# Attention A: the first unit's score rows placed by 0/1 matmuls, the second batch's projections moved beside the first unit's scores

### Which function is being tuned?

```
x = x + attn_a(layernorm(x))      # 2 batches x 1024 tokens x 128; 16 heads of 8, causal, ALiBi, softmax
x = x + moe(layernorm(x))         # 8 experts, top 2
x = x + attn_b(layernorm(x))      # shifted windows of 64, 8 heads of 16
x = x + moe(layernorm(x))
# attn_a: q, k, v = heads(x @ W_query), heads(x @ W_key), heads(x @ W_value)
#         w = softmax((mask(q k^T) + alibi) / sqrt(8));  out = (w v) @ W_proj + b_proj
```

### Which lines change?

The second batch's normalisation, projections and splitting move into unit 0's S1. Both halves of a batch are now normalised together. The q and k rows of the first two pairs of batch 0 are no longer loaded from DRAM: a 0/1 matrix times each of the three parts places them in PSUM, and ScalarE or VectorE copies them to `stacked_k_q`. The other pairs still go through DRAM, in other groups and at other places in SyncE's order. V and Q/K projections take their PSUM banks from the two rings that the scores use.

```diff
 def attention_order():
-    order = []
+    order = [("STATS", 0, 0), ("NORMALISE", 0, 0), ("XT", 0, 0), ("XT", 0, 1), ("STATS", 1, 0),
+             ("QK", 0, 0), ("QK", 0, 1), ("MID", 0, 0), ("MID", 0, 1), ("QK", 0, 2), ("QK", 0, 3),
+             ("ROWS1", 0, 0), ("ROWS2", 0, 0), ("ROWS1", 0, 1), ("ROWS2", 0, 1),
+             ("MID", 0, 2), ("MID", 0, 3), ("NORMALISE", 1, 0)]
+    beside = {0: [("ROWS2", 0, 2), ("ROWS2", 0, 3)], 1: [("ROWS2", 0, 4), ("ROWS2", 0, 5)],
+              3: [("V", 0, 0), ("V", 0, 1)], 6: [("XT", 1, 0), ("XT", 1, 1)], HALF_SCORES + 3: [("MAX", 0, 0)],
+              10: [("QK", 1, 0), ("QK", 1, 1), ("MID", 1, 0), ("MID", 1, 1)], 11: [("V", 1, 0), ("V", 1, 1)],
+              14: [("QK", 1, 2), ("QK", 1, 3), ("MID", 1, 2), ("MID", 1, 3)]}
     for r in range(N_SCORES):
         order.append(("S1", 0, r))
         if r == HALF_SCORES - 1:
             order.append(("JOIN", 0, 0))
-        if r == HALF_SCORES + 3:
-            order.append(("MAX", 0, 0))
+        order += beside.get(r, [])
...
+ROWS1 = [(0, 0, 0), (0, 0, 1)]
+ROWS2 = [(1, 0, 0), (1, 0, 1), (1, 1, 0), (0, 1, 0), (1, 1, 1), (0, 1, 1)]
...
@@ SyncE
             store_parts(0, 0)
-            load_rows(0, first, 0, s_rows[0][0])
             store_parts(0, 1)
-            load_rows(0, first, 1, s_rows[0][1])
-            for half in range(2):
-                load_rows(0, rest, half, s_rows[0][2])
-            for half in range(2):
-                store_parts(1, half)
+            load_group(0, slice(2, 4), s_rows[0][0])
             for n in range(2 * UNITS):
...
+                if n == 2:
+                    load_group(0, slice(4, A_PAIRS), s_rows[0][1])
+                if n == 4:
+                    store_parts(1, 0)
+                    store_parts(1, 1)
+                if n == 6:
+                    load_group(1, slice(0, 2), s_rows[1][0])
+                if n == 8:
+                    load_group(1, slice(2, A_PAIRS), s_rows[1][1])
...
@@ ScalarE
+            def rows_copy(n):
+                entry = ("ROWS2", 0, n)
+                s, half, l = ROWS2[n]
+                act.wait_ge(s_ring2, RING2[entry] + 1)
+                if n == 0:
+                    act.wait_ge(s_fixed, 16 * 4 * BATCH)
+                for g in range(2):
+                    rows = slice(ROW_TILE * g, ROW_TILE * g + PAIR_ROWS)
+                    ins = nc.scalar.copy(rows_of(s, half, l, rows), ps[rows, ring2_bank(entry), :])
+                    ins.then_inc(s_ring2_read if g else s_rows0, 1)
...
@@ VectorE
+            def rest_of(b, m):
+
+                n = 2 * BATCH * b + m
+                dve.wait_ge(s_part1, n + 1)
+                if n >= 2:
+                    dve.wait_ge(s_part3, n - 1)
+                nc.vector.tensor_tensor(rest_s[:, n % 2, :], ps[:, ring1_bank(("QK", b, m)), :], part_s[:, m % 2, m // 2, 0, :],
+                                        ALU.subtract).then_inc(s_ring1_read, 1)
...
@@ TensorE
+            def place_rows(bank, source):
+
+                s, half, l = source
+                pe.wait_ge(s_part3, 2 * half + s + 1)
+                pe.wait_ge(s_const, 48)
+                for n in range(PARTS):
+                    ins = nc.tensor.matmul(ps[:, bank, :], select_s[:, s, l, n, :], part_s[:, s, half, n, :],
+                                           start=n == 0, stop=n == PARTS - 1)
+                return ins
...
+                if u == 0 and r == 0:
                     pe.wait_ge(s_fixed, 16 * 4 * BATCH)
+                    pe.wait_ge(s_rows0, 2)
+                    pe.wait_ge(s_rows0_dve, 2)
+                    pe.wait_ge(s_ring1_read, RING1["ROWS1", 0, 1] + 1)
+                    pe.wait_ge(s_ring2_read, RING2["ROWS2", 0, 1] + 1)
+                if u == 0 and kind == "Y" and l == 0:
+                    pe.wait_ge(s_rows0, len(ROWS2))
+                    pe.wait_ge(s_ring2_read, RING2["ROWS2", 0, len(ROWS2) - 1] + 1)
```

More of the change, by code:

```diff
@@ L131 @@
 ORDER = attention_order()
-RING1 = {e: n for n, e in enumerate(e for e in ORDER if e[0] in ("S1", "CTX", "PROJECT"))}
+RING1 = {e: n for n, e in enumerate(e for e in ORDER if e[0] in ("QK", "ROWS1", "S1", "CTX", "PROJECT"))}
 RING2 = {e: n for n, e in enumerate(
     f for e in ORDER for f in ([("S2", e[1], 2 * e[2]), ("S2", e[1], 2 * e[2] + 1)] if e[0] == "S2" else [e])
-    if f[0] in ("S2", "MAX", "TURN"))}
+    if f[0] in ("XT", "ROWS2", "V", "S2", "MAX", "TURN"))}
 N_RING1, N_RING2 = len(RING1), len(RING2)
+ROWS1 = [(0, 0, 0), (0, 0, 1)]
+ROWS2 = [(1, 0, 0), (1, 0, 1), (1, 1, 0), (0, 1, 0), (1, 1, 1), (0, 1, 1)]
 EARLY = {2: "NORM", 6: "TURN", 8: "ROUTER", 12: "ROUTER_EXP", 19: "WEIGHTS"}
@@ L233, in build @@
         bproj_s = sb("bproj_s", [P, DIM])
[L234 to L238, removed]
+        stats = sb("stats", [P, 2 * QT, 6])
+        mv = sb("mean_var", [P, 2 * QT, 2])
+        var_eps = sb("var_eps", [P, 2 * QT])
+        minus_half = sb("minus_half", [P, 2 * QT])
+        rstd = sb("rstd", [P, 2 * QT])
         v_s = sb("v_ones", [P, BATCH * TILES, A_HEADS, VCOLS])
@@ L317, in build @@
         s_x = [sem(f"x_loaded_{c}") for c in range(QUADS)]
+        s_ident = sem("identity_loaded")
         s_const = sem("constants_loaded")
+        s_bproj = sem("projection_bias_loaded")
         s_wa = sem("attn_a_weights_loaded")
@@ L334, in build @@
         s_parts_out = [sem(f"parts_stored_{n}") for n in range(2 * BATCH)]
-        s_v_psum = sem("v_in_psum")
-        s_v = sem("v_ready")
         s_ones = sem("v_ones_set")
-        s_rows = [[sem(f"score_rows_loaded_{b}_{n}") for n in ("first_0", "first_1", "rest")] for b in range(BATCH)]
+        s_rows = [[sem(f"score_rows_loaded_{b}_{n}") for n in ("first", "rest")] for b in range(BATCH)]
         s_fixed = sem("fixed_rows_loaded")
+        s_rows0 = sem("first_rows_copied_by_act")
+        s_rows0_dve = sem("first_rows_copied_by_dve")
         s_ring1 = sem("dve_ring_filled")
@@ L442, in norm_steps @@
             chain.settle()
-            if g:
-                dve.wait_ge(s_std, g)
-            nc.vector.tensor_scalar_add(var_eps[:], mv[:, :, 1], EPS).then_inc(s_var, 1)
+            dve.wait_ge(s_std, norms_done(g) - 1)
+            nc.vector.tensor_scalar_add(var_eps[:, 0:QT], mv[:, 0:QT, 1], EPS).then_inc(s_var, 1)
             for _ in range(5):
                 yield
-            dve.wait_ge(s_std, g + 1)
-            if g:
-                dve.wait_ge(s_norm_t, g)
+            dve.wait_ge(s_std, norms_done(g))
+            if g > QUADS:
+                dve.wait_ge(s_norm_t, g - QUADS)
+            else:
+                dve.wait_ge(s_ring2, RING2["XT", 1, 1] + 1)
             for t in range(QT):
@@ L460, in norm_pool @@
         def norm_pool(pool, g):
[L462 to L465, removed]
+            pool.wait_ge(s_var, norms_done(g))
+            pool.wait_ge(s_normed, QT * g)
+            nc.gpsimd.tensor_tensor(rstd[:, 0:QT], var_eps[:, 0:QT], minus_half[:, 0:QT], ALU.pow).then_inc(s_std, 1)
         def norm_pe(pe, g, bank=MISC):
@@ L475, in norm_copy @@
             b, col = quad_cols(g % QUADS)
-            act.wait_ge(s_norm_t, g + 1)
+            act.wait_ge(s_norm_t, g - QUADS + 1)
             if r is not None:
@@ L481, in norm_copy @@
             nc.scalar.copy(xn_t[:, b, col:col + QCOLS], ps[:, bank, :]).then_inc(s_xt, 1)
-            if g < QUADS and g % 2:
-                nc.scalar.copy(xn_t[:, b, 0:ROLL], ps[:, MISC, QCOLS - ROLL:QCOLS]).then_inc(s_xt, 1)
         def ring1_bank(entry):
@@ L491, in ring2_bank, with rows_of @@
             return BANKS2[RING2[entry] % len(BANKS2)]
+        def rows_of(s, half, l, rows):
+            if s:
+                return k_rows[0][rows, l, half * QCOLS:(half + 1) * QCOLS]
+            return q_rows[0][rows, half, l, :]
         PARTS_OUT = 16 * 2 * PRODUCTS
@@ L546, in _ @@
             load_x(0)
-            sp.dma_start(ident_s[:], ident).then_inc(s_const, 16)
             load_x(1)
-            for n, w in enumerate((w_q, w_k, w_v, w_proj)):
+            sp.dma_start(ident_s[:], ident).then_inc(s_ident, 16)
+            for n, w in enumerate((w_q, w_k)):
                 sp.dma_start(wa[:, n, :], w).then_inc(s_wa, 16)
+            load_x(2)
+            load_x(3)
+            sp.dma_start(select_s[:], select).then_inc(s_const, 16)
+            for n, w in enumerate((w_v, w_proj)):
+                sp.dma_start(wa[:, 2 + n, :], w).then_inc(s_wa, 16)
             sp.dma_start(ident_b[:], ident_bf).then_inc(s_const, 16)
             sp.dma_start(causal_s[:], causal).then_inc(s_const, 16)
-            sp.dma_start(bproj_s[:], b_proj.partition_broadcast(P)).then_inc(s_wa, 16)
-            load_x(2)
-            load_x(3)
             for b in range(BATCH):
@@ L579, in load_rows, with load_group @@
                     sp.dma_start(q_rows[b][rows, half, pairs, :], q_parts[g]).then_inc(loaded, 16)
-            first, rest = slice(0, 2), slice(2, A_PAIRS)
+            def load_group(b, pairs, loaded):
+                for half in range(2):
```

(162 more changed lines are left out.)

25 lines of the change are left out of this document (9 added, 16 removed).

### Where does the old version spend its time?

One profiled execution on the slowest core, in us unless ns is written; L12 is line 12 of the kernel. 1 busy time (PEld: TensorE's weight loads), 2 busy tenths in 40 slices (PEclk: granted clock), 3 DMA queues, 4 the chain that ended last, 5 costly groups with the idle time before them and its releaser, 6 DMA issues. The chain is left out here.

```text
span 699.2 us, 10715 instructions
## 1 busy us (share of the span) xinstructions
PE 612.3 (88%) x3840; PEld 336.4 (48%) x3840; DVE 452.2 (65%) x849; ACT 348.3 (50%) x652; POOL 259.3 (37%) x301
## 2 busy tenths in 40 slices
PE   3554988888898888899999999988998999999997
PEld 1331332332333322267566666644566666666564
DVE  3458788878887876257657484557976774847432
ACT  1320777777777877734343343436644433435231
POOL 1320121321314343144754655530000746554553
PEclk9765899999999999999999999999989999999999
DMA  4589550000220020030302103000002011030400
GB/s 114 145 165 241 105 80 2 3 2 3 92 58 2 2 62 3 2 121 0 122 0 67 56 0 121 1 0 3 1 1 87 36 50 73 0 122 0 152 15 16
DMA packets 29685, 37.15 MB, mean 53 GB/s; under 512 B 4396, under 2 KB 24244, under 8 KB 29620
## 3 DMA queue, kind: packets, MB, share of 16 engines
q1 hardware_dynamic: 29632, 36.46, 19.1%
HBM read 28.78 MB, written 7.47 MB: 52 GB/s over the span
## 5 line engine op out<-in xcount | busy, mean ns | idle before, releaser
L696 POOL TENSOR_TENSOR hidden<-gated,wide_or_masked 128x512 f32<-128x512 f32 x128 | 166.6, 1306 | 171.2 <-DVE gated L1178 65.2
L971 DVE TENSOR_REDUCE tile_max<-ps 128x2 f32<-128x1024 f32 (+1 forms) x144 | 170.6, 1221 | 34.8 <-PE ps L1357 28.6
L781 ACT ACTIVATE probs<-ps 128x512 f32<-128x512 f32 (+1 forms) x320 | 155.3, 560 | 71.1 <-PE ps L1378 70.8
L1178 DVE SCALAR_TENSOR_TENSOR gated<-ps,bl_s,silu 128x512 f32<-128x512 f32 x128 | 95.8, 749 | 125.8 <-ACT silu L872 97.8
L872 ACT ACTIVATE silu<-ps,bl_s 128x512 f32<-128x512 f32 x128 | 88.1, 689 | 163.8 <-PE ps L1498 162.7
L1496 PE MATMUL ps<-xn_t_hi,w_lo 128*128 128x512 f32 x256 | 140.3, 548 | 1.1 <-DVE ctx_tok L995 0.7
L1508 PE MATMUL ps<-hidden,w_s 128*128 128x512 f32 x256 | 130.5, 594 | 0.0
L1378 PE MATMUL ps<-stacked_k_q 54*128 54x512 bf16 (+3 forms) x384 | 84.1, 339 | 24.0 <-ACT probs L781 16.8
L1498 PE MATMUL ps<-xn_t_hi,w_hi 128*128 128x512 f32 x256 | 100.8, 394 | 0.0
L1497 PE MATMUL ps<-xn_t_lo,w_hi 128*128 128x512 f32 x256 | 99.7, 390 | 0.0
L673 POOL TENSOR_SCALAR_AFFINE_SELECT probs<-probs 128x512 f32<-128x512 f32 x64 | 40.0, 637 | 126.5 <-ACT probs L781 126.5
(11 more groups left out here) (125 smaller groups left out, 617.5 us busy)
## 6 DMA issues: line engine op xcount, KB each, us to landing
wide_or_masked<-expert_weights SPq DMA_DIRECT2D x32, 512.0 KB, 5.4
qk_parts<-scratch SPq DMA_DIRECT2D x48, 128.0 KB, 2.7
stacked_k_q<-qk_parts SPq DMA_DIRECT2D x16, 288.0 KB, 9.3
scratch<-in_wl SPq DMA_DIRECT2D x1, 2048.0 KB, 9.8
stacked_k_q<-qk_parts SPq DMA_DIRECT2D x16, 96.0 KB, 2.6
w_s<-in_wl SPq DMA_DIRECT2D x2, 512.0 KB, 4.7
x_rolled<-in_x SPq DMA_DIRECT2D x2, 256.0 KB, 3.3
stacked_k_q<-max_t SPq DMA_DIRECT2D x32, 6.0 KB
```

What stands on the lines that cost most here:

```text
L696: nc.gpsimd.tensor_tensor(hidden[:, k % 3, :], gated[:, k % 2, :], ew_wide[f_index % 2][:, i // 2, :], ALU.mult).then_inc(s_hid, 1)
L781: nc.scalar.activation(probs[:, k % PROBS, h, 0:w], ps[:, ring2_bank(entry), 0:w], ACT.Exp, scale=A_SCALE).then_inc(s_ring2_read, 1)
L971: nc.vector.tensor_reduce(dst, src, AX.X, ALU.max, negate=True).then_inc(s_ring1_read, 1)
L1178: nc.vector.scalar_tensor_tensor(out=gated[:, k % 2, :], in0=ps[:, 2 * (k % 2) + 1, :], scalar=bl1_s[:, n, 2 + half:3 + half], in1=silu_s[ ...
```

### What were the times without the change?

| what | us |
|---|---|
| median of 3 runs (lowest, highest) | 701.88 (701.26, 701.95) |
| profiled execution, and its span | 700.97, 699.2 |
| busy in the span: TensorE, VectorE, ScalarE, GpSimd | 612.3, 452.2, 348.3, 259.3 |
| last values of the second batch copied (ScalarE, L753) | 44.14 |
| first S1 matmul of unit 0 (L1343) | 44.20 |
| first S2 matmul of unit 0 (L1378) | 70.15 |

### Faster or slower?

New time over old: 0.9771, so faster.

The changed kernel takes 686.06 us (median of 4 runs, 685.48 to 686.53), the kernel before 701.91 us beside it (701.26 to 703.28): 15.9 us less, a ratio of 0.9771 with a 95% interval of 0.9754 to 0.9789. The forecast was 693.0 us, 687.5 to 698.5, so the kernel is faster than the range allowed. The profiled execution took 685.48 us, its span is 683.8 us against 699.2 us before, so the traces have 15.4 us to explain.

What follows compares the result with a forecast made beforehand. VectorE's reductions of unit 0's 18 score tiles were taken to hold the second pass: some 18.5 us gained at their start, about 10 given back inside. The forecast was 701.9 less 8.9, 693.0 us, range 687.5 to 698.5.

Steps and rivals of the forecast that it cites:

- The first reduction near 27 instead of 45.65 us: Start of unit 0's first pass: the wait for second-batch preparation goes, so VectorE's first reduction gains some 18.5 us.
- The gaps inside the first pass: Unit 0's S1: inserted placements, projections, transposes and values make score tiles and VectorE wait, giving back about 10 us.
- The 8.9 us taken off in the forecast: Whole kernel: predicted net gain, subtracted from 701.9 to give 693.0 us.
- Nothing of the second pass can start before VectorE has reduced unit 0's 18 score tiles: Unit 0, first 70 us: those reductions hold the second pass; they should end near 58 instead of 66.4 us.
- Later units take their rows early enough, and their pace is not touched: Units after unit 0: rows from DRAM arrive in time, so everything behind simply shifts with the reductions' end.
- The way it could have been slower: S1 tiles: half-clock TensorE with float32 projections holds up most tiles 0.7 us more, 12 us, giving 705; slower chance 0.04.

### Why was the prediction wrong?

**Main cause.** Unit 0 of attention A first makes score tiles whose row maxima VectorE reduces (the first pass, S1), and then makes them again with these maxima for ScalarE's exp (the second pass, S2). This second pass starts 11.9 us earlier in the changed kernel (first exp at 58.85 instead of 70.79 us), and 11.7 of the 15.4 us between the profiles are there at the end of attention A. Two things held that start, and each had to go: SyncE's queue, in which 24 stores of the second batch stood ahead of the first row maxima, and the first pass, which started late. With SyncE's order alone changed, the first exp came at 65.36 us and the kernel took 695.93 us; with all of the change except the later place of these stores, it came at 71.84 us and the kernel took 698.66 us. So the order alone brought 5.4 us of that start, the rearranged first pass alone none, and both together 11.9: the start is the later of two chains. In the second of these two kernels the stores were also later than before, as they wait for the second batch's low parts, and these were done at 61.5 us instead of 45.4.

Point by point:

- *The first reduction near 27 instead of 45.65 us.* It came at 26.03, in part by luck. The low parts were expected near 19.5 us and were done at 18.9. The placements and their copies were put at 5 us and took 6.0, up to 24.9 us, as ScalarE's copies had waited for the fixed position rows until 22.53; the second batch's normalisation, added as 2.2 us, took 2.14 but ran beside these copies.
- *The gaps inside the first pass, 4 us at the second tile, 2 at the fifth, 3 for each of two pairs of projections, 1 for the rest, "about 10 us".* These terms add to 13, not 10; the sum was added wrongly. The trace shows 13.0: 4.16 at the second tile, then 0.93 and 0.34, 4.03 and 2.44 for the two pairs of projections, 1.11 behind the values. With the right sum, 18.5 less 13 would have put the end of the reductions 5.5 us earlier, near 60.9 us; they ended at 60.33. Corrected, this would have moved the forecast to about 696 us, further from the result, so it hid part of the next error. (The 8.9 us taken off in the forecast do not follow from its terms either: 18.5 less 10 is 8.5.)
- *"Nothing of the second pass can start before VectorE has reduced unit 0's 18 score tiles", and all behind shifts with the end of those.* This is the step that failed. The first steps of the second pass need the maxima of the first half only, and those were ready at 56.25 us in the kernel before. They waited 11.1 us on SyncE, whose 24 stores occupied its queue from 46.78 to 67.39 us, and TensorE's weight loads sat 5.4 us until the transfer landed. The change issues these stores later, and the maxima leave at 42.07 us. That adds 5.6 us (11.63 at the next unit's first maxima, less 6.07) to the 6.1 us by which the reductions end earlier. Once the maxima are there, the second pass begins right behind the first pass's last tile in TensorE's program, before VectorE has reduced it: at 58.44 us, with the reductions ending at 60.33. The diff showed the move, and the waits view of the kernel before showed the 5.4 us; the prediction priced neither and carried the gap between the end of the reductions and the second pass over as if it were fixed.
- *Later units take their rows early enough, and their pace is not touched.* Right in attention A: the lead is 11.63 us at unit 1's first maxima and 11.72 us at unit 6's.
- *What the prediction did not have: the late stage.* 2.7 us more came between the fourth copy of y and the fifth copy of expert weights on ScalarE, mostly in attention B, where the kernel before ran 6.8 us at half the granted clock and the changed kernel did not (69.02 against 66.33 us). The code of that stage is the same in both, and the kernel before, with nothing but a delay of its start, took 66.35 us for it. So the stretch does not belong to the old order of work as such; whether the change keeps it away for good is not shown. The time since the start does not settle it: two other kernels, the one with SyncE's order alone and the one with all of the change but the second batch's place, reached that stage at 459.99 and 459.82 us, and the first had such stretches (69.28 us), the second none (66.35 us). The Trainium skill's page "TensorE: Matmul & The Clock Gate", section "What's actually happening", describes the gate as following TensorE's recent activity on a count that does not start with the kernel. These two kernels agree with that as far as two profiles can. What exactly makes the clock fall there, and in how many executions, stays open.
- *The rest.* About 0.4 us appear in the first mixture of experts and 0.6 us behind the last copy of y; no run isolated them. In sum, 6.1 us from the earlier end of the reductions, 5.6 from SyncE's order, 2.7 from the late stage and 1.0 of the rest make the 15.4 us between the profiles.

**What each part is worth.** Measured at the first exp of unit 0: 70.79 us before; 65.36 with SyncE's order alone; 63.55 with the placements as well, the second batch still ahead; 58.85 with the second batch beside the scores too. Without the placements, the rest in place, 67.64. So putting the second batch beside the scores loses 2.3 us through DRAM (67.64 against 65.36) and gains 4.7 with the 0/1 matmuls (58.85 against 63.55): through DRAM, the first tile comes 6.8 us later and the fifth waits for the second half's rows, and the whole takes 696.88 us.

**The way it could have been slower**, a further 0.7 us on most tiles while TensorE runs projections at half its clock, did not occur: VectorE's gaps stand at the tiles that have an inserted step just ahead of them, and elsewhere the reductions follow each other every 1.15 us (five in 5.74 us), as before the change (twelve in 13.65 us).

### What carries over to other kernels?

A stage that ends late is held by the later of several chains, so list everything that its first instruction waits for, a small DMA among them, and price each from the waits view before crediting a faster compute chain. A transfer of 6 KB behind 24 stores in a queue that issues in order leaves when they have been issued, here 11.1 us after its data were ready: put transfers that the next stage waits for ahead of those that nobody needs for several units. And add the terms up again after writing them down.

### What did the runs show of the hardware that was not expected?

- The time that SyncE takes to issue like stores differs: 12 stores of 128 KB took 7.77 us (0.65 each) in the kernel before from 20.32 us on, and the 24 from 46.78 us, right behind four loads of 96 KB and eight of 288 KB, took 20.56 us (0.86 each). Of these, the first thirteen took 13.5 us and the last eleven 7.0, so that only those nearest the loads were slow. No run isolated the loads as the reason.
- The half-clock stretches are not fixed to places in the program. In the profile of the kernel before delayed by 6.0 us, the one in attention B (2.7 us) is gone, and there is one in unit 1 (2.5 us) that the other profile does not have. The kernel before, whose runs had a mean granted clock of 0.950 to 0.961, ranged from 700.1 to 704.2 us; in the batch of thirteen, the two at 0.950 took 703.8 and 704.2 us and the two at 0.958 took 700.7 and 700.9. So differences below about half a per cent between single profiles of this kernel can come with the clock alone.
